# Who issues the stores of a 49-tile table, and how many buffers they have

**Trace summary.** How to read it: one execution, slowest core, us unless ns; L and a number is a source line. 1 busy time by engine, 2 the same in 40 slices (tenths; PEclk the granted TensorE clock), 3 DMA queues, 4 the chain that set the end, 5 groups by cost and what they waited for, 6 DMA issues and landing times.

```text
span 2645.0 us, 60756 instructions
## 1 busy us (share of the span) xinstructions
PE 2360.4 (89%) x16503; PEld 1237.0 (47%) x16503; DVE 1755.8 (66%) x3888; ACT 1267.1 (48%) x3788; POOL 1765.7 (67%) x1808
## 2 busy tenths in 40 slices
PE   7897887887877887878888899999999999999998
PEld 3443443443433443334457355555555555555554
DVE  5653001113444556667883799999999999999996
ACT  3443555555555555556556333333334444444443
POOL 1034777777777777777740677777777777777773
PEclk9898889889888888889899899999999999999999
DMA  8876888888899999999984788888888888888875
GB/s 246 224 237 200 239 238 243 243 252 259 271 269 259 259 266 273 271 284 288 292 253 180 201 223 225 229 229 230 230 232 218 212 212 213 213 210 213 213 211 113
DMA packets 327047, 619.92 MB, mean 234 GB/s; under 512 B 99239, under 2 KB 154121, under 8 KB 326793
## 3 DMA queue, kind: packets, MB, share of 16 engines
q0 software_dynamic: 149600, 453.73, 62.3%
q1 hardware_dynamic: 110757, 123.41, 15.3%
q10 hardware_dynamic: 66640, 42.18, 5.2%
HBM read 486.62 MB, written 132.51 MB: 234 GB/s over the span
## 4 chain that ended last, share of the span: by engine, by line
PE 53%; POOL 12%; DMA 12%; issue 11%; DVE 7%; ACT 2%; POOLq 2%; ACTq 1%; SPq 0%; DVEq 0%
PE psum L1578 15%; PE psum L1599 9%; PE psum L1589 7%; PE psum L1552 6%; PE psum L1613 6%; POOL rows_alone L630 5%; POOL work L630 5%; DMA rows_alone<-table,src_idx 5%; PE psum L1430 3%; PE psum L1410 3%; PE psum L1444 2%; DMA left<-id,pos 1%; DMA src_idx<-in_src_g 1%; DMA work<-table,src_idx 1%; DMA work<-in_x 1%
## 5 line engine op out<-in xcount | busy, mean ns | idle before, releaser
L630 POOL DMA_INDIRECT rows_alone<-table,src_idx x784 | 780.5, 996 | 261.3 <-issue 214.1
L630 POOL DMA_INDIRECT work<-table,src_idx x784 | 774.8, 988 | 269.0 <-issue 221.0
L1578 PE MATMUL psum<-late,big 64*128 64x512 f32 x1568 | 408.9, 625 | 2.1 <-DVE big L1301 2.0
L1444 PE MATMUL psum<-net 128*128 128x256 f32 (+1 forms) x1176 | 368.6, 435 | 8.3 <-ACT net L825 7.5
L1301 DVE TENSOR_TENSOR big<-psum,work 128x768 f32<-128x768 f32 x392 | 369.5, 943 | 0.0
L1301 DVE TENSOR_TENSOR big<-psum,rows_alone 128x768 f32<-128x768 f32 x392 | 369.5, 943 | 0.0
L1236 DVE TENSOR_SCALAR deg<-late 128x1 f32<-128x1 f32 x49 | 7.5, 154 | 499.0 <-DMA late<-acc 495.4
L825 ACT ACTIVATE net<-psum 128x256 f32<-128x256 f32 x588 | 195.9, 380 | 250.3 <-PE psum L1444 244.5
L1599 PE MATMUL psum<-big 128*32 128x256 f32 x4704 | 289.7, 379 | 0.0
L1410 PE MATMUL psum<-rows_alone,pick 128*32 128x512 f32 x784 | 133.4, 759 | 149.1 <-DMA rows_alone<-table,src_idx 145.0
L1444 PEld LDWEIGHTS psum<-net 128*128 128x128 f32 (+1 forms) x1176 | 201.6, 198 | 130.8 <-issue 114.2
(11 more groups left out here) (198 smaller groups left out, 3157.9 us busy)
## 6 DMA issues: line engine op xcount, KB each, us to landing
hidden<-net ACTq DMA_DIRECT2D x98, 256.0 KB
big<-hidden SPq DMA_DIRECT2D x196, 128.0 KB, 3.7
acc<-work POOLq DMA_DIRECT2D x76, 256.5 KB
out<-big POOLq DMA_DIRECT2D x76, 256.0 KB
acc<-late SPq DMA_DIRECT2D x50, 256.5 KB, 4.2
out<-late SPq DMA_DIRECT2D x50, 256.0 KB, 3.4
late<-acc SPq DMA_DIRECT2D x49, 256.5 KB
work<-in_x SPq DMA_DIRECT2D x49, 256.0 KB, 3.0
```

The lines of the kernel that those rows point to most:

```text
L630: nc.gpsimd.indirect_dma_start(rows[s][:, j * D:(j + 1) * D], None, table, bass.IndirectOffsetOnAxis(ap=src_idx[s][:, j:j + 1], axis=0)).t ...
L1444: nc.tensor.matmul(psum[:, 5 + n, 0:HALF], w, h, start=True, stop=True).then_inc(net_layer[n], 1)
L1578: nc.tensor.matmul(psum[:, 2 * i2 + a, :], h3_in[part, s, i2 * P:(i2 + 1) * P], w4_sb[part, :], start=True, stop=True).then_inc(x_.weights, 1)
```

**Starting point.**

- median of 3 runs: 2656.31 us (2655.82 to 2661.92)
- the profiled execution: 2646.58 us, its span 2645.0 us
- busy share of PE, DVE, ACT, POOL: 89%, 66%, 48%, 67%
- mean granted TensorE clock: 0.935
- stage E, ACT's first copy to the last store's landing: 1365.3 to 1459.4 us
- stage C, end of the last wide VectorE instruction: about 1411 us
- 1430 to 1450 us: PE, ACT, DVE, POOL busy: 19.03, 14.27, 0, 0 us of 20

**Task.**

```python
# layer 0: mean of the neighbours' rows, two products, normalisation, residual
h = jnp.maximum(_layernorm(x, axis=-1), 0.0)
x = x + _L0_gnn_ref(h, src, dst, W_self, b_self, W_neigh, gamma, beta, alpha)
# layer 1: every node's row through W_up, then messages along the edges
h = jnp.maximum(_layernorm(x, axis=-1), 0.0)
x0 = h[:, :128] @ W_up0 / sqrt(128)                    # the table that the
x1 = einsum('num,uv->nvm', h1, W_up1) / sqrt(128)      # edges gather from
tpw = mlp(edge_attr_8) @ W_mlp4
msg = products of tpw, x0[src], x1[src], edge_attr_4
x = x + (segment_sum(msg, dst) through W_out0, W_out1) / 10
```

**Modification.** GpSimd issues the 49 stores in place of ACT, in a loop of its own after its last additions of stage B; it waits for each scaled tile by the semaphore `e_upc`. The scaled rows have three buffers in place of two, each with a semaphore `e_out`. The wait for the last stores goes from ACT to GpSimd.

```diff
-        h2T_t, up_t = carve(rows_in_work.rearrange("p a b -> p (a b)"), [(3, D), (2, D)])
+        h2T_t, up_t = carve(rows_in_work.rearrange("p a b -> p (a b)"), [(3, D), (3, D)])
-        e_out = [sem(f"e_table_out{s}") for s in range(2)]
+        e_out = [sem(f"e_table_out{s}") for s in range(3)]
@@ gpsimd
             for w in range(GROUPS - 2, GROUPS):
                 add_sums(NG - 2 * (GROUPS - w), w % 2, w)
+            for n in range(NT):
+                pool.wait_ge(e_upc, n + 1)
+                pool.dma_start(table1[n * P:(n + 1) * P, :], up_t[:, n % 3, :]).then_inc(e_out[n % 3], 16)
             pool.wait_ge(bm.added, GROUPS * 16)
+            for s in range(3):
+                pool.wait_ge(e_out[s], (NT + 2 - s) // 3 * 16)
             barrier(pool, 2)
@@ scalar
             def e_step(n):
 
-                if 0 <= n - 3 < NT:
-                    m = n - 3
-                    act.wait_ge(e_upc, m + 1)
-                    act.dma_start(table1[m * P:(m + 1) * P, :], up_t[:, m % 2, :]).then_inc(e_out[m % 2], 16)
                 if n < NT:
                     act.wait_ge(e_T, n + 1)
                     if n >= 3:
@@
-                    if m >= 2:
-                        act.wait_ge(e_out[m % 2], m // 2 * 16)
-                    nc.scalar.activation(up_t[:, m % 2, :], psum[:, 3 + m % 2, :], ACT.Identity,
+                    if m >= 3:
+                        act.wait_ge(e_out[m % 3], m // 3 * 16)
+                    nc.scalar.activation(up_t[:, m % 3, :], psum[:, 3 + m % 2, :], ACT.Identity,
                                          scale=scale2[:, m:m + 1]).then_inc(e_upc, 1)
 
-            for n in range(NT + 3):
+            for n in range(NT + 2):
                 e_step(n)
-            for s in range(2):
-                act.wait_ge(e_out[s], (NT + 1 - s) // 2 * 16)
             barrier(act, 2)
```

**Outcome.** Run time went down by 0.53%.

With the change the kernel takes 2645.25 us (median of 4 runs, 2642.62 to 2646.01); the kernel before took 2659.05 us beside it (4 runs, 2655.82 to 2661.92). The ratio is 0.9947, 95% interval 0.9929 to 0.9964: 14 us faster, between 10 and 19.

A forecast was written before the change was run, and what follows sets the result against it. ACT's pace in the 49-tile table stage set the barrier's time; with TensorE pacing, 72 + 2 + 5 + 5 us make about 84 for 94, so 2656.3 - 10 = 2646 us, between 2636 and 2660.

The forecast's parts named there:

- That ACT set the pace, and that TensorE would at 1.34 us: Table stage: ACT paces at 1.64 us a turn; with GpSimd issuing, TensorE does, at 1.34 to 1.53 us.
- How soon a buffer returns: GpSimd's table stores: 2.8 us plus at most 1.1 us for 256 KB, 3.9 us from issue to landing.
- The waits beside the large load: Table stage, beside the large load issued at 1411 us: some 5 us of waiting.
- The sum, term by term: Table stage: 72 us of turns, 2 to start, 5 to the last landing, some 5 waiting: about 84 us for 94.
- What the forecast put at nothing: Barrier after the table stage: ACT's drain goes with the move; no time was counted for GpSimd's drain.
- The rival, slower by 31 us with stores that land after 6.5 us: Table stage: GpSimd's stores land after 6.5 us, 2.40 us a tile, about 2687 us; chance of slower 0.10.

**Why the prediction was right, and which of its terms were not.**

The kernel was forecast at 2646 us, 10 us faster, and took 2645.25 us, 14 us faster than the kernel before beside it (ratio 0.9947, 0.9929 to 0.9964).

**The main cause.** The stage of the 49 tiles was paced by ACT. In each turn of 1.64 us ACT ran nothing for 0.46 us: it waited for the end of its own scaling (0.69 us), issued the store (0.33 us), and only then began the next copy. The change takes the store out of ACT's stream and gives the scaled rows a third buffer; then TensorE sets the pace, 1.35 us a turn, and the stage falls from 94.1 to 77.4 us. The 48 turns from the first scaling to the last took 89.5 us before and 72.3 after, all waits included. Of these 17.2 us, 13.9 are 48 turns of 0.29 us less. The other 3.3 are waits for stores, which cost less once ACT is no longer the pace: TensorE goes on meanwhile, and ACT catches up with turns of 1.04 to 1.07 us, where before it had none under 1.63 until the last two tiles. Neither part of the change does it alone. Three buffers with ACT's store where it was left the turn at 1.63 us and gave 0.16% (ratio 0.9984, 0.9969 to 0.9998). GpSimd's store with two buffers was 0.33% slower than the kernel before (1.0033, 1.0017 to 1.005). With three buffers and ACT's store only moved behind the copy, the turn was 1.34 us and the ratio 0.9936 (0.9913 to 0.9958), so what counts is that the store no longer stands, waiting, ahead of the copy, and not which engine issues it. With the second engine, though, the way round a buffer is longer, and that is why the third buffer is needed.

**That ACT set the pace, and that TensorE would at 1.34 us**: right. After a long wait TensorE had turned a tile in 1.34 us in the trace before, and that is the turn of the steady parts of the trace after, 1.35 us, with ACT's waits ended by TensorE.

**How soon a buffer returns**: the mis-sized term. The forecast took 3.9 us from GpSimd's issue to the landing, a small transfer's 2.8 us plus 1.1 us for the bytes, and so 1.42 us a turn in the sum and 1.53 at the slow end. The median store landed after 2.3 us, only 0.3 us later than ACT's 2.0, so three buffers allow (0.98 + 2.3 + 0.1) / 3 = 1.13 us a turn (scaling to issue, issue to landing, landing to the next scaling) and do not bound the steady part. The small transfer, a load of 0.5 KB, took 2.8 us alone and so more than the whole 256 KB store; it was the wrong transfer to build on. The forecast also left out 0.28 us from the end of the scaling to the issue.

The Trainium skill, "DMA: Bandwidth & Descriptors", section "Anatomy of one DMA — SWDGE (gpsimd) path", gives a fixed part of about 2.0 us plus the bytes over 436 GB/s for such a DMA; for 262,144 bytes that is 2.6 us as an estimate. The trace has 2.3 us, 0.3 less. The same page, "Issuing engine by pattern", gives a simple store to SyncE and holds the hardware path (SyncE and ACT) to be generally faster than GpSimd's; the traces agree where nothing held the stores up, with 2.0 against 2.3 us. (With the store moved behind the copy, ACT's stores had a median of 2.3 us over the stage as well, and 2.0 in its last 18 us.)

**The waits beside the large load** (5 us in the sum): too small. ACT waited 10.8 us in all for stores in the trace after, 4.97 us of it once beside the load of 1568 KB; with the catching up, some 7.5 us of it reached the stage's length (72.3 less 48 turns of 1.35 us). Before it was 11.6 us (14.7 in a second trace), so the third buffer hardly cut these waits at the faster pace; with ACT's slower pace it did, to 5.1 us.

**The sum, term by term.** Forecast were 72 us of turns and 5 of waiting, 2 to start and 5 for the last tile, 84 in all. The trace has 72.3 us for turns and waits together, 1.85 to the first scaling and 3.3 from the last scaling to its landing, 77.4 in all.

**What the forecast put at nothing**: the drain of GpSimd, the instruction with which each engine arrives at the barrier; the forecast only counted ACT's drain as gone. GpSimd now comes last to the barrier, and its drain takes 6.64 us after the last store has landed. Before, it had drained long ahead, and ACT's last landing to its next instruction was 0.75 us; after, the same distance is 7.1 us. With the drain replaced by a plain increment the other engines went on 0.06 us after the landing. GpSimd's two drains, at the two barriers of the kernel, in the trace before and in the one after (shortest, median and longest in ns, start of the first and of the last):

```profile
L222 POOLq DRAIN  x2: 2627/3350/4072, 247.0 to 1369.2; - x2
L222 POOLq DRAIN  x2: 4072/5354/6635, 247.3 to 1449.8; - x2
```

So the trace before already had drains of 2.6 and 4.1 us, from which some microseconds could have been forecast. What a drain does in that time, and why it is longer behind the 49 stores, no run shows.

So the stage was 7 us shorter than forecast (77.4 for 84) and the hand-over 6.4 us longer than assumed. The two errors cancelled, by luck: the forecast of 10 us met the 10.4 us between the two traces (84.5 against 94.9 us to the next stage's start). The pace, on which the forecast rests, was not luck: it was read from the trace before and is in the trace after.

**The rival, slower by 31 us with stores that land after 6.5 us**, did not come about. Those 6.5 us belong to the larger four of eight stores issued within 4.5 us at the kernel's start; they still took 6.5 us in the trace after, while the median spaced store landed in 2.3. That the eight held each other up is the likely reading, and not tested; beside the large load three of the spaced stores took 6.4 to 8.8 us too, but three are not the pace.

**What stays open**: how much of the drain's 6.64 us is to be had. Without it the kernel took 2641.71 us (ratio 0.9942, 0.992 to 0.9964), which is not told apart from the full change's 0.9947. In its one trace the next stage began 3.9 us earlier but ran its first 20 us at a granted clock of 0.50 against 0.64, and most of the lead was gone 28 us into it. Open too is how much of the 14 us is the stage: two traces of the kernel before have 94.9 and 98.0 us up to the next stage's start and one of the kernel after has 84.5, a gain of 10.4 to 13.5 us.

**What to carry to other kernels.**

A DMA issue that waits for its own engine's last result leaves the engine with nothing to run until it has been issued, here 0.46 us a turn, 0.33 of it the issue; put it behind an instruction that is ready, and nearly all of it hides under that one. Moving it to another engine does the same, but lengthens the way by which a buffer returns (here 0.28 us from the end of the scaling to the issue, and 0.3 us more to the landing), so count the buffers by that loop: 3.38 us a loop was no gain with two of them and enough with three. An engine that is not the pace makes up part of its waits (7.5 of 10.8 us reached the stage's length here), one that is the pace hardly any (10.8 of 11.6 us). And look at who arrives last at the next barrier, and with what drain.

**What the runs showed that was not expected.**

- GpSimd's drain at the barrier took 6.64 us behind the last of its 49 stores, the same to the hundredth with two buffers and with three, although all stores had landed; in the kernels in which ACT issued the stores it took 2.63 us there. Without it the hand-over took 0.06 us.
- A plain 256 KB store costs GpSimd 0.54 us of busy time, its accumulating store 1.01 us (both medians; 0.89 is the least of the 76).
- The time at which the stages ahead end varies by 13.6 us between executions (1363.1 to 1376.8 us) with the same instructions, so two single traces 1.6 us apart hid a difference of 14 us; the stage's own length was the safer reading, though that too differed by 3 us between two traces of one kernel.
- In one execution TensorE began the last stage at a granted clock of 0.50 for 20 us, where the six other traces had 0.56 to 0.71, and the rest of the kernel took 5 us more.
